# First product of a complex mask pipeline: signal stationary and mask moving, scaled signals spread over nodes through DRAM

## The edit

`products_sm` now has the signals stationary (128 columns) and `En` moving (193 columns): 6 matmuls for a tile instead of 12, each of which the trace shows as two instructions. The result stands with (real/imaginary, batch, node) on the partitions and frequencies along the row, so the mixing factor of a row is one number for each partition and goes into `products` as a scalar operand. The scaled signals of two tiles are transposed on TensorE (`turn_z`), copied by VectorE (`copy_z`), stored to DRAM with each row written eight times, and loaded again with one row for each partition (`spread_z`, on the queue that also loads the masks). `mixed_signal` and the spread mixing factors (`mixX`) are gone. The sums over j are 386 numbers wide instead of 512; they are turned back once for each channel on TensorE (`finish_smears`), and the last additions move from GpSimd to VectorE but for one. `scaled_signal` and `inverse_sums` run one tile earlier.

```diff
 # SyncE
-            def load_mix(c, par, it):
-                wait(eng, szm_ready, past((it - 1) * N))
-                eng.dma_start(mixX[:, par, :, :].rearrange("p n q -> p (n q)"),
-                              mix_d.rearrange("(c n) q -> c (n q)", n=N)[c, :].unsqueeze(0).to_broadcast([P, N * BI])
-                              ).then_inc(mixX_loaded[par], 16)
+            def spread_z(it, p):
+                q = it * (N // 2) + p
+                eng.wait_ge(z_copied, q + 1)
+                wait(eng, prod_ready, past(2 * q - 2))
+                for j in range(2):
+                    eng.dma_start(z_d[p % 2, j].rearrange("r (b i) t -> (r b) i t", i=N),
+                                  zrow[(3 * j + 1) * B:(3 * j + 3) * B, :].unsqueeze(1).to_broadcast([2 * B, N, HALF])
+                                  ).then_inc(z_stored, 16)
+                eng.wait_ge(z_stored, past(32 * (q + 1)))
+                for rows in HALVES:
+                    eng.dma_start(zspread[rows, p % 2, :, :, :],
+                                  z_d[p % 2].rearrange("j r q t -> q j r t")).then_inc(z_loaded[p % 2], 16)
             def refill(l, n, it):
                 for j in range(N):
+                    if j in (2, 4, 6):
+                        spread_z(it - 1, j // 2)
                     eng.wait_ge(Et_ready, past((it - 1) * N + j + 1))
                     load(l, n, j)
...
 # GpSimd
-                eng.tensor_tensor(szT[:, j, :, 0:3 * B], v, zinv[:, j % 2, :].unsqueeze(2).to_broadcast([P, SCH, 3 * B]),
+                eng.tensor_tensor(szT[:, :, j, :], v, zinv[:, j % 2, :].unsqueeze(2).to_broadcast([P, SCH, 3 * B]),
                                   ALU.mult).then_inc(szT_ready, 1)
-            def mixed_signal(t, j, par):
-                eng.wait_ge(szT_ready, t + 1)
-                eng.wait_ge(prod_ready, past(t))
-                eng.tensor_tensor(
-                    szm[:, :, :].rearrange("p k (q b i) -> p k q b i", q=3, i=N),
-                    szT[:, j, 0:2, 0:3 * B].rearrange("p k (q b) -> p k q b", b=B).unsqueeze(4).to_broadcast([P, 2, 3, B, N]),
-                    mixX[:, par, j, :].rearrange("p (b i) -> p b i", i=N).unsqueeze(1).unsqueeze(1).to_broadcast([P, 2, 3, B, N]),
-                    ALU.mult).then_inc(szm_ready, 1)
...
-                a = acc[:, par, :, :, :]
-                eng.tensor_tensor(a, a, prod[:, :, :, :], ALU.add).then_inc(acc_done, 1)
+                a = acc[:, par, :, :]
+                eng.tensor_tensor(a, a, prod[:, :, :], ALU.add).then_inc(acc_done, 1)
...
 # TensorE
             def products_sm(t, j, par):
                 eng.wait_ge(En_ready, t + 1)
                 eng.wait_ge(prod_ready, past(t))
-                for k, n in ((0, P), (1, REST)):
-                    for m in range(SCH):
-                        for ri in range(2):
-                            last = eng.matmul(SMT[0:n, k, :], En[:, j % 2, ri, m, k * P:k * P + n],
-                                              sigs[par][:, m, (1 - ri) * BI:(3 - ri) * BI],
-                                              start=(m == 0 and ri == 0), stop=(m == SCH - 1 and ri == 1))
+                for m in range(SCH):
+                    for ri in range(2):
+                        last = eng.matmul(SM, sigs[par][:, m, (1 - ri) * BI:(3 - ri) * BI], En[:, j % 2, ri, m, :],
+                                          start=(m == 0 and ri == 0), stop=(m == SCH - 1 and ri == 1))
                 last.then_inc(sm_psum, 1)
+            def turn_z(t, j):
+                eng.wait_ge(szT_ready, t + 2)
+                eng.sem_inc(pe_gate, 1)
+                turn(Z0, szT[:, 0, j:j + 2, :].rearrange("p j q -> p (j q)"))
+                turn(Z1, szT[0:REST, 1, j:j + 2, :].rearrange("p j q -> p (j q)")).then_inc(z_psum, 1)
...
                     products_sm(t, j, par)
+                    if j % 2 == 1 and not (last and j == N - 1):
+                        turn_z(t + 1, (j + 1) % N)
                 if j + 4 >= 0:
                     transpose_squares(t + 4, j + 4)
                 if j + 1 >= 0:
                     if it is not None:
                         scratch_free(j, f, fetch)
+                        if j % 2 == 1 and not (last and j == N - 1):
+                            eng.wait_ge(z_copied, it * (N // 2) + (j + 1) // 2 + 1)
                     transpose_raw(t + 1, j + 1, 1).then_inc(im_ready, 1)
...
+                eng.wait_ge(acc_done, past(it * ADDS))
+                for k, n in ((0, P), (1, REST)):
+                    for v, to in enumerate((ident, con("turned", ALLP))):
+                        last = eng.matmul(IS[0:n, (2 + k) * P:(3 + k) * P], acc[:, par, v, k * P:k * P + n], to,
+                                          start=(v == 0), stop=(v == 1))
                 last.then_inc(t1_psum, 1)
...
 # VectorE
+            def copy_z(q):
+                eng.wait_ge(z_psum, q + 1)
+                eng.wait_ge(z_stored, past(32 * q))
+                eng.sem_inc(dve_gate, 1)
+                eng.tensor_copy(zrow[:, 0:P], Z0)
+                eng.tensor_copy(zrow[:, P:HALF], Z1).then_inc(z_copied, 1)
-            def products(t, j, it, f, par):
+            def products(t, c, j, it, f, par):
                 eng.wait_ge(sm_psum, past(t + 1))
-                eng.wait_ge(szm_ready, past(t + 1))
+                p = j // 2
+                eng.wait_ge(z_loaded[p % 2], 32 * (it * 2 + p // 2 + 1))
...
-                m = SMT.rearrange("p k (w q) -> p k w q", w=2)
-                eng.tensor_tensor(to.rearrange("p k w (v q) -> p k w v q", v=2), windows(szm[:, :, :]).rearrange("p k w (v q) -> p k w v q", v=2),
-                                  m.unsqueeze(3).to_broadcast([P, 2, 2, 2, BI]), ALU.mult).then_inc(prod_ready, 1)
+                eng.scalar_tensor_tensor(to, SM.unsqueeze(1).to_broadcast([P, 2, HALF]), mixcol[:, c, j:j + 1],
+                                         zspread[:, p % 2, j % 2, :, :], ALU.mult, ALU.mult).then_inc(prod_ready, 1)
...
-                if j + 1 >= 0:
-                    inverse_sums(t + 1, j + 1)
+                if j + 2 >= 0:
+                    inverse_sums(t + 2, j + 2)
                 if j + 3 >= 0:
                     magnitudes(t + 3, j + 3)
...
+                    if j % 2 == 1 and not (last and j == N - 1):
+                        copy_z(it * (N // 2) + (j + 1) // 2)
```

More of the change, by code:

```diff
@@ L61 @@
 _at = 0
-for _name, _n in (("ident", P), ("samebatch", P), ("rows2", P), ("groupmean", P),
-                  ("batchof", P), ("nodeof0", P), ("nodeof1", P), ("onehot", N), ("same", P)):
+for _name, _n in (("ident", P), ("samebatch", P), ("rows2", P),
+                  ("batchof", P), ("nodeof0", P), ("nodeof1", P), ("onehot", N), ("same", P), ("turned", P)):
     COLS[_name] = (_at, _n)
@@ L88, in constants @@
         put(f"nodeof{h}", (batchof & (i[:, None] == h * TMJ + jg[None, :])) * 1.0)
+    put("turned", (np.arange(P)[:, None] % BI == np.arange(P)[None, :] % BI) * (ri[None, :] - ri[:, None]) * 1.0)
     put("onehot", (i[:, None] == np.arange(N)[None, :]) * 1.0)
@@ L126, in smear_layers @@
         Et = sb("Et", P, 4, 2, SCH, HALF)
[L127 to L132, removed]
+        szT = sb("szT", P, SCH, N, 3 * B)
+        zrow = sb("zrow", 2 * 3 * B, HALF)
+        zspread = sb("zspread", P, 2, 2, 2, HALF)
+        prod = sb("prod", P, 2, HALF)
+        acc = sb("acc", P, 2, 2, HALF)
+        shared = sb("shared", P, 4 * P)
+        tail = shared[:, :].rearrange("p (k w q) -> p k w q", k=2, w=2)
+        xT = shared[:, 0:SCH * P].rearrange("p (k q) -> p k q", q=P)
+        tmall = sb("tmall", P, TMH, 2 * TMP)
         mixB = sb("mixB", P, TMH, P)
@@ L169, in smear_layers @@
         lrow = sb("lrow", P, 3, N)
-        mix_d = nc.dram_tensor("mix_rows", (C * N, BI), F32, kind="Internal").ap()
+        z_d = nc.dram_tensor("z_rows", (2, 2, 2, BI, HALF), F32, kind="Internal").ap()
         QT = ps("QT", P, SCH, 512)
@@ L174, in smear_layers @@
         IS = ps("IS", P, 2 * 512)
-        SMT = IS[:, 768:1024].rearrange("p (k q) -> p k q", q=P)
+        SM = IS[:, 1024 - HALF:1024]
+        Z0 = IS[0:2 * 3 * B, 1024 - HALF - P:1024 - HALF]
+        Z1 = WR[0:2 * 3 * B, 3 * 512 - REST:3 * 512]
         def slots(bank, at, stride, count, size):
@@ L179, in slots @@
             return bass.AP(a.tensor, a.offset, [a.ap[0], (stride, count), (1, size)])
-        WN0, RE0, TM0 = 0, 831, HALF
+        WN0, RE0, TM0 = 0, 1024 - HALF, HALF
         WN = slots(WR, WN0, WIDE, SCH, HALF)
-        RE = slots(WR, RE0, SLOT, SCH, HALF)
+        RE = slots(WR, RE0, HALF, SCH, HALF)
         IM = slots(IS, 0, SLOT, SCH, HALF)
@@ L210, in smear_layers @@
         szT_ready = sem("szT_ready")
-        szm_ready = sem("szm_ready")
+        z_psum = sem("z_psum")
+        z_copied = sem("z_copied")
+        z_stored = sem("z_stored")
+        z_loaded = [sem(f"z_loaded{k}") for k in range(2)]
         wr_ready = sem("wr_ready")
@@ L222, in smear_layers @@
         u_ready = sem("u_ready")
```

(116 more changed lines are left out.)

27 lines of the change are left out of this document (7 added, 20 removed).

## The program it belongs to

```python
x = x + conv(_gn(x), knowledge_mask, polarization, gauss_mean, gauss_std)   # four times

def conv(x, knowledge_mask, polarization, gauss_mean, gauss_std):           # x: 8 x 8 x 11 x 384
    sig = jnp.fft.fft(x, n=S, axis=-1)
    mask = isoftmax(knowledge_mask, axis=-2)
    ...
    sm = jnp.einsum('bics,jcst->bijct', sig, mask)
    colA = sig[:, None] * sm
    tm = jnp.einsum('bjct,jcst->bjcs', sig, mask)
    colB = sig[:, :, None] * tm[:, None]
    smearA = jnp.fft.irfft(colA[..., :half], n=S, axis=-1)
    smearB = jnp.fft.irfft(colB[..., :half], n=S, axis=-1)
    entangled = jnp.cos(pol) * smearA + jnp.sin(pol) * smearB
    mix = jnp.exp(-0.5 * jnp.square((corr - mean_i) / std_i))[..., None]
    y = jnp.sum(mix * entangled + (1.0 - mix) * x[:, :, None], axis=2) / N
```

## The kernel as it stood

| | before |
|---|---|
| time, median of 3 runs | 2883.07 us (2882.53 to 2885.9) |
| the profiled execution's own time | 2880.53 us |
| its span | 2878.7 us |
| mean granted TensorE clock | 0.972 of full speed |
| TensorE (PE) busy | 2596.6 us, 90% |
| GpSimd (POOL) busy | 2510.3 us, 87% |
| ScalarE (ACT) busy | 2295.7 us, 80% |
| VectorE (DVE) busy | 2225.8 us, 77% |
| DMA | 444.11 MB, the queue 44.5% of 16 engines' span |
| chain that ended last | PE 48%, DVE 19%, issue 12%, POOL 10%, ACT 9% |

### Profiler output for the unedited kernel

One profiled execution on the slowest core, in us unless ns is written; L12 is line 12 of the kernel. 1 busy time (PEld: TensorE's weight loads), 2 busy tenths in 40 slices (PEclk: granted clock), 3 DMA queues, 4 the chain that ended last, 5 costly groups with the idle time before them and its releaser, 6 DMA issues.

```text
span 2878.7 us, 79108 instructions
## 1 busy us (share of the span) xinstructions
PE 2596.6 (90%) x28232; PEld 2431.1 (84%) x28232; DVE 2225.8 (77%) x5216; ACT 2295.7 (80%) x3472; POOL 2510.3 (87%) x2223
## 2 busy tenths in 40 slices
PE   3999999999799999999979999999997999999997
PEld 3888898889689888898868898889886889898896
DVE  5778787787687887878858777787876877878776
ACT  5888888888488888888858888888885888888886
POOL 2999899899499999899959898899995988999997
PEclk8999999999899999999989999999998999999999
DMA  5544444444244444444424444444443444444443
GB/s 182 177 153 163 159 162 164 153 159 160 95 162 157 153 170 157 169 150 156 166 92 153 163 164 161 161 153 161 162 150 108 153 158 162 159 154 165 157 167 101
DMA packets 152268, 444.11 MB, mean 154 GB/s; under 512 B 6964, under 2 KB 8372, under 8 KB 151732
## 3 DMA queue, kind: packets, MB, share of 16 engines
q1 hardware_dynamic: 151860, 438.62, 44.5%
HBM read 437.42 MB, written 1.17 MB: 152 GB/s over the span
## 4 chain that ended last, share of the span: by engine, by line
PE 48%; DVE 19%; issue 12%; POOL 10%; ACT 9%; DVEq 1%; DMA 1%; POOLq 0%; SPq 0%; ACTq 0%
PE IS L646 19%; PE QT L605 6%; PE WR L605 6%; PE WR L662 6%; DVE expT L858 4%; PE IS L723 4%; PE IS L605 4%; ACT wT L403 3%; DVE scr L929 2%; POOL qsum L493 2%; POOL wT L499 2%; ACT expT L411 2%; DVE prod L892 2%; PE IS L742 2%; ACT squares L396 2%
## 5 line engine op out<-in xcount | busy, mean ns | idle before, releaser
L396 ACT ACTIVATE squares<-raw 128x2304 f32<-128x2304 f32 x358 | 756.9, 2114 | 124.2 <-POOL qsum L493 124.2
L493 POOL TENSOR_TENSOR qsum<-squares 128x1152 f32<-128x1152 f32 x357 | 751.9, 2106 | 31.5 <-ACT squares L396 31.5
L411 ACT ACTIVATE expT<-expT,negk 128x384 f32<-128x384 f32 x1065 | 643.0, 607 | 107.6 <-DVE negk L861 104.8
L499 POOL TENSOR_TENSOR wT<-wT,expT 128x768 f32<-128x768 f32 x355 | 649.8, 1830 | 10.2 <-ACT expT L411 10.0
L646 PE MATMUL IS<-sig_even,En 128*128 128x128 f32 (+1 forms) x4608 | 581.6, 285 | 44.9 <-issue 33.2
L858 DVE CUSTOM_DVE_ANT_0 expT<-QT,wT 128x384 f32<-128x384 f32 x1065 | 535.5, 552 | 90.2 <-ACT wT L405 69.4
L646 PEld LDWEIGHTS IS<-sig_even,En 128*128 128x128 f32 (+1 forms) x4608 | 540.6, 172 | 75.5 <-issue 70.9
L403 ACT ACTIVATE wT<-QT,tiny 128x1152 f32<-128x1152 f32 x356 | 432.6, 1215 | 201.8 <-PE QT L605 201.5
L877 DVE TENSOR_TENSOR Et<-IS,wT 128x579 f32<-128x579 f32 x353 | 267.2, 757 | 331.1 <-PE IS L605 328.8
L646 PE MATMUL IS<-sig_odd,En 128*65 128x128 f32 (+1 forms) x3840 | 457.1, 276 | 12.0 <-DVE prod L892 12.0
L605 PE MATMUL QT<-cst,qsum 128*128 128x128 f32 x3204 | 422.1, 276 | 48.8 <-DVE kmax L858 38.5
(11 more groups left out here) (131 smaller groups left out, 3403.4 us busy)
## 6 DMA issues: line engine op xcount, KB each, us to landing
raw<-L_knowledge_mask SPq DMA_DIRECT2D x358, 1152.0 KB, 5.3
mixX<-mix_rows SPq DMA_DIRECT2D x44, 256.0 KB, 3.3
dft<-dft_table SPq DMA_DIRECT2D x1, 1152.0 KB, 16.4
idft<-idft_table SPq DMA_DIRECT2D x1, 768.0 KB, 17.4
xall<-x SPq DMA_DIRECT2D x1, 576.0 KB
out<-xall SPq DMA_DIRECT2D x1, 576.0 KB, 4.8
cst<-consts_table SPq DMA_DIRECT2D x1, 516.0 KB
xall<-x SPq DMA_DIRECT2D x1, 480.0 KB
```

The source lines that it names most:

```text
L396: eng.activation(squares[:, :, :], raw[:, j % RAW, :, :], ACT.Square).then_inc(squares_ready, 1)
L411: e = eng.activation(a, a, ACT.Exp, bias=negk[:, j % 4, k:k + 1], accum_out=zsum[:, j % 4, k:k + 1])
L493: eng.tensor_tensor(qsum[:, j % 2, :, :], v[:, :, :, 0], v[:, :, :, 1], ALU.add).then_inc(qsum_ready, 1)
L499: eng.tensor_tensor(w[:, 0:2, :], w[:, 0:2, :], e[:, 0:2, :], ALU.mult)
```

## Expected

TensorE and GpSimd were taken to bind together inside a layer, with TensorE still leading afterwards at about 2430 us. 2883 - 170 (TensorE's net saving) - 30 (idle time) gave about 2680 us, 8 times in 10 within 2580 to 2800.

## Measured

The kernel now needs 1.1% more time.

The kernel became slower: 2917.08 us against 2883.07 us, both medians of four runs; the ratio is 1.0109, 95% interval 1.0078 to 1.0140. The forecast was 2680 us.

A forecast was written before the change was run, and what follows sets the result against it.

The forecast's parts named there:

- VectorE stays about level: narrower products, two small copies more per pair.: VectorE's work inside a layer, 83.13 of 100 us busy before, was to stay about the same.
- 2883 - 170 - 30: Whole kernel: time before, less TensorE's net saving, less idle time caused by GpSimd, giving about 2680 us.
- the 170 us less work for TensorE: TensorE, net: 257 us less in the first product, against added turns and turning back at about 45 us each.
- 30 us of idle time that were to go: Whole kernel: a little idle time that GpSimd caused was to vanish, taken as 30 us.
- 193 columns cost about 185 ns: First product on TensorE: 0.96 ns a column at both measured widths, so 4224 instructions make 781 us.
- 257 us less on TensorE: First product: 781 us instead of 1038.7, before the added turns and turning back are counted.
- The spreading is a loop ... I expect it hidden, barely: Copy, store, load, product, next copy: store and load perhaps 9 us, engines about 3, under two tiles of about 7.3 us.
- the forecast's strongest way to a slower kernel: Spreading's store and load each queue behind a whole mask: loop near 20 us a pair, about 3100 us if half suffer.
- some 45 us of turns: Added TensorE work: two turns for each pair of tiles, at some 125 ns an instruction.
- the relief of GpSimd: GpSimd loses the mixed signals' 300.7 us and about a quarter of the sums' 393.5, near 400 us in all.

## Looking back

### Why the prediction was wrong

**The main cause of the slowdown is a new wait on VectorE.** The change lets VectorE copy the turned signals just before it makes the masks of the next tile. The turns follow the first product on TensorE, so those masks, which need nothing from that product, now wait for it: 231.9 us of idle time before a copy of 283 ns. TensorE then waits for the masks, 255.1 us instead of 88.1. With copies of the same length that wait for no turn, and with turns and spreading kept, the kernel took 2763.43 us instead of 2917.08: the wait costs 154 us (134 where the spreading was left out as well, 2863.81 against 2730.31), and it alone turns a gain of about 120 us into a loss of 34.

**The step that failed: "VectorE stays about level: narrower products, two small copies more per pair."** As a sum of work this holds (2225.8 us busy before, 2183.3 after). But a copy that reads what TensorE has just written was priced by its duration alone, not by what it waits for and what stands behind it in the engine's order. The forecast then set the time by the busiest engine and took the rest for overlapped; after the change even TensorE was busy for only 89.62 us of 100 inside a layer. In the forecast's sum, 2883 - 170 - 30, the 170 us less work for TensorE were right: its busy time was 2596.6 us before and 2428.6 with copies that wait for no turn (2492.1 in the kernel after, at a lower clock). The term that failed is the last, 30 us of idle time that were to go. TensorE's idle time (span less busy time) rose from 282 to 421 us; with copies that wait for no turn it was 328, and in no run below 305, although GpSimd had over 420 us less to do.

**"193 columns cost about 185 ns", 257 us less on TensorE: right.** With turns, copies and spreading left out, the first product took 435.3 + 347.3 = 782.6 us, against 781 forecast and 1038.7 before, and the kernel 2685.97 us:

```profile
L634 PE MATMUL IS<-En,sig_even 128*128 128x193 f32 x2304 | 435.3, 340 | 45.5 <-issue 33.3 <-DVE prod L897 6.7 <-ACT signext L453 5.5
...
L634 PE MATMUL IS<-En,sig_odd 128*128 128x193 f32 x1920 | 347.3, 330 | 4.8 <-DVE prod L897 4.8
```

In the kernel after the same instructions took 838.9 us, since more of them ran at the lower clock (0.94 on average against 0.982).

**The clock was not in the sum, and by an estimate it made the wait dearer.** The stretches of one step with the second product and of the next, across the end of the loop over channel pairs, in the kernels before and after and in the one whose copies wait for no turn (length, busy us of TensorE, its weight loads, VectorE, ScalarE and GpSimd, the granted clock, DMA share, GB/s):

```profile
1596.50:1604.60 8.10, 8.10 (x151) 7.87 (x151) 6.08 (x17) 6.58 (x11) 7.49 (x8) 1.00 0.53 183
1604.60:1613.90 9.30, 7.16 (x53) 7.05 (x52) 5.23 (x14) 6.21 (x10) 8.49 (x8) 0.82 0.39 130
```

```profile
1616.50:1624.90 8.40, 6.88 (x130) 6.30 (x129) 6.19 (x17) 7.47 (x11) 6.57 (x7) 0.98 0.73 256
1624.90:1636.45 11.55, 9.03 (x47) 8.68 (x46) 5.17 (x15) 4.73 (x9) 5.62 (x5) 0.57 0.46 144
```

```profile
1528.80:1536.40 7.60, 7.60 (x142) 7.31 (x141) 6.25 (x17) 6.60 (x11) 6.92 (x7) 1.00 0.76 268
1536.40:1544.70 8.30, 4.88 (x38) 4.64 (x37) 5.15 (x15) 5.74 (x9) 4.33 (x5) 1.00 0.68 181
```

After the change TensorE is idle for 1.5 us of the first stretch and for 2.5 us more at the loop's end. In the second the mean granted clock is 0.57, so most of it lies at 1.2 GHz, and a first product that takes 2.18 us at 2.4 GHz took 4.20. Without the wait TensorE is busy throughout the first stretch, and in this pair of steps the clock stays at 1.00, although the gap at the loop's end, about 3 us, is no shorter. But in the kernel before TensorE was busy throughout the first stretch too, and behind a gap of 2.1 us the mean clock was 0.82: these three pairs alone do not show what the wait does to the clock. The Trainium skill (TensorE: Matmul & The Clock Gate, "Part 1: The HAM clock gate") says that this clock has two rates and follows how busy TensorE has been; the two rates show in these rows, the rest they bear out only in part.

From product to product, the 16 steps in which the loop starts over take 9.44 us on average before, 11.01 after and 10.15 without the wait, which makes 14 of the 154 us. Over the whole run the clock was 0.94 with wait and spread, 0.963 with the wait but no spread, 0.966 with the spread but no wait and 0.972 with neither. No run separates the wait itself from the slower clock that came with it, but TensorE's account gives an estimate: from the profiled execution with the wait to the one without, spread kept, the span fell by 157.0 us, of which 93.5 were idle time of TensorE, and 63.5 came from the same 24740 matmul instructions being busy for less time.

**"The spreading is a loop ... I expect it hidden, barely": half right.** Products waited only 18.8 us for it (14.3, and 4.5 for the first product of a channel), and its queueing, the forecast's strongest way to a slower kernel, did not come: store and load took 3.1 and 3.4 us, not a whole mask each. Left out, it still gave 53 us, or 33 where the wait at the copies was gone too. What makes up the rest, beside the products' wait, was not isolated. Leaving it out, with the wait at the copies still there, took 49 us off the busy time of TensorE's same instructions and 8 off its idle time, and the clock rose from 0.94 to 0.963; where the wait was gone too, it was 5 and 22 us.

**The gain itself was too large.** With all the added work and traffic but without the wait the kernel takes 2763.43 us, not 2680: 44 us for turns and copies as work and 33 for the spread, above the 2685.97 us of the kernel without the three. That this last time lies so near the forecast is partly luck, since the forecast had counted some 45 us of turns in. What the relief of GpSimd by 435 us gave was not tested alone. In the run without the wait ScalarE (2290 us busy) and VectorE (2194) stand close behind TensorE (2429), and VectorE and TensorE still wait for each other, 163.7 and 148.5 us at the masks.

### What to carry to other kernels

Price a small operation that links two engines by what it waits for and by what stands behind it in its engine's order, not by its length: ask at each new wait where the producer will be when the consumer gets there. If it must wait, put independent work of that engine ahead of it, as far as buffers allow; no run here tried that with the real turned signals. The Trainium skill (PSUM — Partial Sum Buffer, "PSUM bank collisions raise a hardware error") says that two engines may not use one PSUM bank in the same 32 partitions at once; no run here shows it, and by it the copy could not simply be put later in this kernel, where the turned signals lie in banks that the transposes of the next masks need.

Here, with four engines busy for 71 to 86% of the time, less work for the busiest one did not shorten the run: a wait of 1.5 us on average (231.9 us in 152 places), in nearly every second tile, outweighed it.

### What the runs showed of the hardware that was not expected

A copy of 48 x 65 numbers from SBUF to SBUF on VectorE took from 178 to 2109 ns, with a median of 1814, beside GpSimd's additions, while the same copy out of PSUM took 207 to 211. A probe that replaces a wait by "harmless" data has to keep the kind of memory, or it measures something else.

Two of VectorE's operations with two inputs in SBUF got faster in the kernel after, where GpSimd had less to do: the differences from the group means in the statistics (64 x 384) took 1860 ns on average before and 867 after, those of the normalisation (128 x 384) 1567 and 766. A third, which keeps the old values (`xall<-scr,keep,xall`), got slower, 798 and 929 ns. The cause was not tested.
